# A decoder block in fp32: the self-attention stage makes its scores two groups ahead and orders ScalarE and VectorE anew within a slot

**Trace summary.** One profiled execution on the slowest core, in us unless ns is written; L12 is line 12 of the kernel. 1 busy time (PEld: TensorE's weight loads), 2 busy tenths in 40 slices (PEclk: granted clock), 3 DMA queues, 4 the chain that ended last, 5 costly groups with the idle time before them and its releaser, 6 DMA issues. The chain is left out here.

```text
span 3227.3 us, 50841 instructions
## 1 busy us (share of the span) xinstructions
PE 3018.3 (94%) x19312; PEld 2477.8 (77%) x19312; DVE 1646.6 (51%) x3608; ACT 1348.0 (42%) x2298; POOL 700.2 (22%) x721
## 2 busy tenths in 40 slices
PE   5889998978999999999999949999999999999997
PEld 4667777756788777778777738888888888888886
DVE  5888888873556556666566633333333333333321
ACT  5677777764555555555555511111111111111111
POOL 0000000011111221112121033243434343434332
PEclk9889999989999999999999969999999999999999
DMA  3011111123111111111111022141313131313122
GB/s 100 24 35 44 37 45 45 46 82 121 42 50 38 45 38 56 51 38 42 41 52 34 25 74 75 54 97 55 96 55 96 56 95 56 95 57 94 57 71 37
DMA packets 93875, 189.72 MB, mean 59 GB/s; under 512 B 17568, under 2 KB 27552, under 8 KB 91712
## 3 DMA queue, kind: packets, MB, share of 16 engines
q1 hardware_dynamic: 79168, 158.68, 16.1%
q0 software_dynamic: 14592, 29.43, 5.1%
HBM read 140.25 MB, written 47.82 MB: 58 GB/s over the span
## 5 line engine op out<-in xcount | busy, mean ns | idle before, releaser
L1777 ACT ACTIVATE f_hf<-f_h 128x448 f32<-128x448 f32 x256 | 139.4, 544 | 1014.1 <-PE f_h L1804 958.0
L1748 DVE CAST f_hh<-f_hf 128x448 fp32r<-128x448 f32 x256 | 105.9, 414 | 847.0 <-ACT f_hf L1777 822.0
L1819 PE MATMUL f_y<-f_w2h,f_hh 128*128 128x512 f32 x896 | 357.5, 399 | 0.0
L1819 PE MATMUL f_y<-f_w2h,f_hl 128*128 128x512 f32 x896 | 354.0, 395 | 0.0
L1819 PE MATMUL f_y<-f_w2l,f_hh 128*128 128x512 f32 x896 | 352.2, 393 | 0.0
L1707 POOL TENSOR_TENSOR f_w1l<-f_raw,f_w1h 128x512 fp32r<-128x512 f32 x128 | 182.4, 1425 | 778.6 <-DVE f_w1h L1731 778.5
L1396 ACT ACTIVATE c_s_sb<-c_s_sb,c_nmx 112x750 f32<-112x750 f32 x256 | 236.1, 922 | 159.6 <-DVE c_nmx L1239 156.6
L1388 ACT COPY c_pT<-psum 125x672 f32<-125x672 f32 x256 | 184.6, 721 | 224.3 <-PE psum L1496 223.2
L1804 PE MATMUL f_h<-f_xTh,f_w1h 128*128 128x448 f32 x1024 | 255.2, 371 | 2.9 <-DVE f_xTl L1736 1.4
L1496 PEld LDWEIGHTS psum<-a_ident,c_s_sb 112*125 112x125 f32 x1536 | 193.5, 189 | 79.9 <-issue 76.2
L1804 PE MATMUL f_h<-f_xTl,f_w1h 128*128 128x448 f32 x1024 | 250.7, 366 | 0.0
(11 more groups left out here) (252 smaller groups left out, 5766.6 us busy)
## 6 DMA issues: line engine op xcount, KB each, us to landing
f_raw<-in_w SPq DMA_DIRECT2D x128, 512.0 KB, 4.2
h_craw<-in_ctxT SPq DMA_DIRECT2D x16, 1125.0 KB, 5.1
a_x_in<-in_x SPq DMA_DIRECT2D x9, 896.0 KB, 5.5
a_xr<-in_x SPq DMA_DIRECT2D x8, 896.0 KB, 6.0
x_dram<-a_xr SPq DMA_DIRECT2D x8, 896.0 KB, 4.8
q_dram<-a_q SPq DMA_DIRECT2D x32, 224.0 KB, 5.4
h_q<-q_dram SPq DMA_DIRECT2D x16, 448.0 KB, 5.4
c_x<-x_dram SPq DMA_DIRECT2D x16, 448.0 KB, 4.9
```

The lines of the kernel that those rows point to most:

```text
L1748: dve.tensor_copy(hs[0][:, l % 2, c * HC:c * HC + HC], hf[:, c, :]).then_inc(h_hi, 1)
L1777: act.activation(hf[:, c, :], H[:, 0:HC], ACT.Gelu_apprx_tanh).then_inc(free, 1)
L1819: mm = pe.matmul(Y[t][:], hs[a][:, l % 2, 128 * t:128 * t + 128], w2s[b][:, l % NSLOT, :], start=j == 0 and q == 0, stop=last_of_expert(l) ...
```

**Starting point.**

| | before |
|---|---|
| median of three runs | 3229.51 us (3229.1 to 3232.17) |
| profiled execution, its own time | 3229.13 us |
| span of the profile | 3227.3 us |
| PE busy | 3018.3 us (94%) |
| DVE busy | 1646.6 us (51%) |
| ACT busy | 1348.0 us (42%) |
| POOL busy | 700.2 us (22%) |

**Reference program.**

```python
def rational_softmax(scores, eps=1e-6):
    num = 0.5 * (1.0 + scores * jax.lax.rsqrt(1.0 + scores * scores))
    return num / (jnp.sum(num, axis=-1, keepdims=True) + eps)

# x: (16, 224, 512), 16 heads of 32
qkv = layernorm(x) @ w_qkv.T
scores = einsum('bhtd,bhsd->bhts', q, k) * scale + alibi      # masked: -10000 where s > t
out = einsum('bhtd', rational_softmax(scores), v)
x = x + out @ w_out.T
x = x + cross_attention(layernorm(x), ctx_768, mask)           # 8 heads of 64, 750 keys
x = x + experts(layernorm(x))                                  # 8 experts, the best 2, capacity 896
```

**Modification.** Only the first stage is changed. In a slot TensorE now makes the values product first, then the first list of units, then the scores of the group two ahead, then the second list. ScalarE starts a slot with the reciprocal of the row sums and the first list's units, goes on with square and root of the group two ahead, the off-diagonal part of the next group, the square of the root (split off as `squares`), the high part of this slot's output, and ends with the second list's units. VectorE makes the output first; the old `numerator` is cut into `root_error` and `numerator`, with the low part of the output and the residuals placed between. The low and the high part of an output now belong to the slot that made it. PLAN moves Q, K and OUT units so that what the scores need is made a slot earlier, the start makes the scores of two groups and Q3, and the normalisation of `xr` is cut in two halves.

```diff
-    PLAN = {0: (["Q3", "T2c3"], ["OUT2", "OUT3"]),
-            1: (["K3"], ["V2", "V3", "T1c0"]),
+    PLAN = {0: (["K3", "T2c3"], ["OUT2", "OUT3"]),
+            1: (["V2", "V3", "T1c0"], []),
             2: (["Z0", "T1c1"], ["Z1"]),
             3: (["Z2", "T1c2"], []),
-            4: (["Z3", "T1c3"], ["OUT0"]),
-            5: (["Q0", "T2c0"], ["K0", "OUT1"]),
-            6: (["Q1", "T2c1"], ["K1", "V0"]),
-            7: (["V1", "T2c2"], ["Q2", "K2"])}
+            4: (["Z3", "T1c3"], ["OUT0", "OUT1"]),
+            5: (["Q0", "T2c0"], ["K0", "Q1"]),
+            6: (["K1", "T2c1"], ["V0", "Q2"]),
+            7: (["V1", "T2c2"], ["K2", "Q3"])}
...
-    START = ["T1c0", "T1c1", "T1c2", "T1c3", "Q0", "K0", "Q1", "K1", "V0", "V1", "Q2", "K2"]
+    START = ["T1c0", "T1c1", "T1c2", "T1c3", "Q0", "K0", "Q1", "K1", "V0", "V1", "Q2", "K2", "Q3"]
...
-        def numerator(i, n):
+        def root_error(i, n):
             dve.wait_ge(rr_made, i * NG + n + 1)
             dve.scalar_tensor_tensor(u_sb, u_sb, 1.0, q_sb, ALU.add, ALU.mult).then_inc(m_made, 1)
+
+        def numerator(i, n):
             dve.wait_ge(p_made, i * NG + n + 1)
...
@@ VectorE @@
         def body(i, kind):
             for s in range(NG):
-                late = [u for u in units(kind, s - 1, 1) if u[0] == "T"] if s > 0 else []
-                if s > 0:
-                    lo_of_output(i, s - 1)
-                elif kind != "first":
-                    lo_of_output(i - 1, NG - 1)
-                for unit in late:
-                    lo_of_transpose(i, kind, unit)
-                if has_step(kind, s + 1):
-                    product_signed(*step(i, s + 1))
-                    numerator(*step(i, s + 1))
+                for unit in units(kind, s - 1, 1) if s > 0 else ():
+                    if unit[0] == "T":
+                        lo_of_transpose(i, kind, unit)
+                output(i, s)
+                for unit in units(kind, s, 0):
+                    if unit[0] == "T":
+                        lo_of_transpose(i, kind, unit)
                 if s == 0 and kind in ("second", "mid"):
                     refine(0, i + 1)
                 if s == 1 and kind != "first":
                     refine(1, i - 1)
-                output(i, s)
-                for unit in units(kind, s, 0):
-                    if unit[0] == "T":
-                        lo_of_transpose(i, kind, unit)
-                for unit in units(kind, s, 1):
-                    if unit[:3] == "OUT":
-                        residual(i, kind, unit, i - 1 if unit in ("OUT2", "OUT3") else i)
+                outs = [u for u in units(kind, s, 1) if u[:3] == "OUT"]
+                if has_step(kind, s + 2):
+                    product_signed(*step(i, s + 2))
+                lo_of_output(i, s)
+                for unit in outs[:1]:
+                    residual(i, kind, unit, i - 1 if s == 0 else i)
+                if has_step(kind, s + 2):
+                    root_error(*step(i, s + 2))
+                for unit in outs[1:]:
+                    residual(i, kind, unit, i - 1 if s == 0 else i)
+                if has_step(kind, s + 2):
+                    numerator(*step(i, s + 2))
+                for unit in outs:
+                    residual_statistics(i, kind, unit)
...
@@ ScalarE @@
         def body(i, kind):
             for s in range(NG):
-                if s > 0:
-                    hi_of_output(i, s - 1)
-                elif kind != "first":
-                    hi_of_output(i - 1, NG - 1)
-                if has_step(kind, s + 1):
-                    roots(*step(i, s + 1))
+                reciprocal(i, s)
+                for unit in units(kind, s, 0):
+                    evacuate(i, kind, unit)
                 if s == 0 and kind in ("second", "mid"):
                     root_of(0, i + 1)
                 if s == 1 and kind != "first":
                     root_of(1, i - 1)
-                reciprocal(i, s)
-                for unit in units(kind, s, 0):
-                    evacuate(i, kind, unit)
-                late = units(kind, s, 1)
-                for unit in late[:1]:
-                    evacuate(i, kind, unit)
-                if s == 1 and kind in ("second", "mid"):
-                    normalise(0, i + 1, x_in, x_in)
-                if s == 2 and kind != "first":
-                    normalise(1, i - 1, xr, xn2)
+                if has_step(kind, s + 2):
+                    roots(*step(i, s + 2))
                 if has_step(kind, s + 1):
                     off_diagonal(*step(i, s + 1))
-                for unit in late[1:]:
+                if has_step(kind, s + 2):
+                    squares(*step(i, s + 2))
+                hi_of_output(i, s)
+                for unit in units(kind, s, 1):
                     evacuate(i, kind, unit)
+                if s == 0 and kind in ("second", "mid"):
+                    normalise(0, i + 1, x_in, x_in)
+                if s in (1, 2) and kind != "first":
+                    normalise(1, i - 1, xr, xn2, 2 * s - 2, 2 * s - 1)
...
@@ TensorE @@
         def body(i, kind):
             for s in range(NG):
-                if s == 1:
-                    made_before(i, kind)
-                if s == 2:
-                    made(i, kind, "Q3", "K3")
-                if s == 7 and kind != "last":
-                    made(i, kind, "Q0", "K0")
-                if has_step(kind, s + 1):
-                    scores(*step(i, s + 1))
                 if s == 4:
                     made(i, kind, "V2", "V3")
                 values(i, s)
                 for unit in units(kind, s, 0):
                     run(i, kind, unit)
+                if s == 0:
+                    made_before(i, kind)
+                if s == 1:
+                    made(i, kind, "K3")
+                if kind != "last" and s in (6, 7):
+                    made(i, kind, f"Q{s - 6}", f"K{s - 6}")
+                if has_step(kind, s + 2):
+                    scores(*step(i, s + 2))
                 if kind == "first" and s == 4:
                     pe.wait_ge(w_lo, KC + len(pieces))
                 for unit in units(kind, s, 1):
                     run(i, kind, unit)
```

More of the change, by code:

```diff
@@ L216, in self_attention @@
     o_hi, o_lo = sem("o_hi"), sem("o_lo")
-    PLAN = {0: (["Q3", "T2c3"], ["OUT2", "OUT3"]),
-            1: (["K3"], ["V2", "V3", "T1c0"]),
+    PLAN = {0: (["K3", "T2c3"], ["OUT2", "OUT3"]),
+            1: (["V2", "V3", "T1c0"], []),
             2: (["Z0", "T1c1"], ["Z1"]),
             3: (["Z2", "T1c2"], []),
-            4: (["Z3", "T1c3"], ["OUT0"]),
-            5: (["Q0", "T2c0"], ["K0", "OUT1"]),
-            6: (["Q1", "T2c1"], ["K1", "V0"]),
-            7: (["V1", "T2c2"], ["Q2", "K2"])}
-    PLAN_LAST = {0: (["Q3", "T2c3"], ["OUT2", "OUT3"]),
-                 1: (["K3"], ["V2", "V3"]),
+            4: (["Z3", "T1c3"], ["OUT0", "OUT1"]),
+            5: (["Q0", "T2c0"], ["K0", "Q1"]),
+            6: (["K1", "T2c1"], ["V0", "Q2"]),
+            7: (["V1", "T2c2"], ["K2", "Q3"])}
+    PLAN_LAST = {0: (["K3", "T2c3"], ["OUT2", "OUT3"]),
+                 1: (["V2"], ["V3"]),
                  2: (["Z0"], ["Z1"]),
                  3: (["Z2"], ["Z3"]),
-                 4: (["T2e0"], ["OUT0"]),
-                 5: (["T2e1"], ["OUT1"]),
+                 4: (["T2e0"], ["OUT0", "OUT1"]),
+                 5: (["T2e1"], []),
                  6: (["T2e2"], ["CK00", "CK01", "CK10"]),
@@ L518, in residual, with residual_statistics @@
             dve.tensor_tensor(xr[:, j, :], xr[:, j, :], gen[b][0:R, :], ALU.subtract).then_inc(gen_free[b], 1)
-            dve.wait_ge(gen_free[b], uses_before(i, kind, unit) + 1)
-            statistics(1, xr, j, stats_made[1])
+        def residual_statistics(i, kind, unit):
+            dve.wait_ge(gen_free[BANK[kind, unit]], uses_before(i, kind, unit) + 1)
+            statistics(1, xr, int(unit[3]), stats_made[1])
         def lo_of_weights(k):
@@ L546, in _ @@
         refine(0, 1)
+        root_error(0, 0)
         numerator(0, 0)
+        product_signed(0, 1)
+        root_error(0, 1)
+        numerator(0, 1)
         for n in range(4, len(pieces)):
@@ L584, in _ @@
         iterations(dve, body)
-        lo_of_output(NIT - 1, NG - 1)
-        residual(NIT + 1, "end", "OUT2", NIT - 1)
-        residual(NIT + 1, "end", "OUT3", NIT - 1)
+        for unit in ("OUT2", "OUT3"):
+            residual(NIT + 1, "end", unit, NIT - 1)
+            residual_statistics(NIT + 1, "end", unit)
         aggregate(1, stats_made[1], NIT)
@@ L597, in root_of, with normalise @@
             act.activation(rstd[half][:], mv[half][:, :, 1], ACT.Abs_reciprocal_sqrt, bias=eps[0:R, 0:1]).then_inc(root_made[half], 1)
-        def normalise(half, n, src, dst):
+        def normalise(half, n, src, dst, *js):
             act.wait_ge(rstd_made[half], n + 1)
-            for j in range(TPI):
+            for j in js or range(TPI):
```

(31 more changed lines are left out.)

**Forecast.** The first stage was taken to set the end, bound by TensorE in heavy slots and a cycle in light ones. Seven iterations giving 42 us plus 2 us in the last made 44 us: 3185 us, range 3167 to 3209.

**Outcome.** Slower: a run takes 1.0% more time than it did.

| | before | after |
|---|---|---|
| median of the timed runs | 3230.69 us (3229.1 to 3232.17) | 3264.01 us (3261.77 to 3266.04) |
| ratio to before, 95% interval | | 1.0103 (1.0086 to 1.0121) |
| span of the profile | 3227.3 us | 3260.4 us |
| ACT held for a DMA ahead of a Z unit, 300 to 600 us | 4.3 us | 18.8 us |

The account below looks back on a forecast made before the run.

Parts of the forecast that it names:

- TensorE limits the heavy slots, a cycle limits the light ones: First stage: TensorE busy all 10 us in heavy slots; in light slots a square-to-square cycle of 9.93 us, TensorE busy 6.99.
- The numerators are ready a slot early, so TensorE can run ahead through the light slots: Light slots of the first stage: scores two groups ahead give numerators a slot early, so TensorE need not wait for them.
- The moved evacuations and products are the same work: First stage: the moved evacuations and Q, K products were taken as the same work; no cost was given for them.
- Scores two ahead break the cycle: Light slots: scores two groups ahead break the cycle of square, root, VectorE steps, output and high part, 9.93 us between squares.
- 6 us of idle time and 1 us of clock recovered in an iteration: First-stage iteration of some 82 us: 6 of about 7.9 us idle TensorE time recovered, plus 1 us for the clock.
- About 0.5 us of wait in a slot for VectorE's low part behind the squares: VectorE in each slot: estimated 0.5 us wait for the late high part, bringing its 68 us an iteration near 72 us.
- The strongest way to the other side, 3267 us: ScalarE empties second-half banks late: 0.9 us more in each of 64 slots, less 20 us gained; slower had chance 0.07.

**Why the prediction was wrong.**

The forecast was 3185 us, faster by 44 us; the measured ratio was 1.0103 (1.0086 to 1.0121), slower by 33 us.

The main cause of the loss is two waits that come from ScalarE's new order, each worth about 25 us. Together they cost 57 us, against 24 us that the rest of the change gains. First, the change cut the normalisation of `xr` in two and put its second half at the very end of slot two. The DMA queue's program waits for it before it reloads `xr`, and the store of Z0 stands behind that reload, so the queue was released 3.5 us into slot three, where the kernel before released it 0.3 us ahead of that slot. ScalarE then waited 6.0 to 6.6 us in each middle iteration (1.3 to 1.6 us in three of the five before) until it could write Z2 over the stored half, and TensorE stood 9.1 us ahead of slot four. With the store moved ahead of the reload the ratio fell to 1.0021 (1.0011 to 1.0031); with the normalisation in one piece again, and the queue untouched, to 1.0018 (1.0009 to 1.0028). Second, ScalarE now takes the off-diagonal part of the next group behind the square and root of the group two ahead, and in slots where TensorE has no unit behind the scores it stood 3.35 us for scores that it did not need. With the off-diagonal part first, and the store left as in the change, the ratio was 1.0025 (1.0015 to 1.0034), and with this and the moved store together 0.9927 (0.9908 to 0.9945), that is faster than the kernel before.

Point by point:

- *TensorE limits the heavy slots, a cycle limits the light ones.* Right. After the change a window in the heavy slots has TensorE busy 10.00 of 10 us, as before, and in the middle iterations all waits ahead of the values product stand in slots two to four.
- *The numerators are ready a slot early, so TensorE can run ahead through the light slots.* This is the step that failed. The values product needs two halves of a numerator. VectorE's half was a slot early; ScalarE's half, the off-diagonal part, was queued behind the roots of the scores just made, so it was as late as if nothing had been made ahead: TensorE stood 3.35 us, and 0.52 us with the off-diagonal part first. The order of the calls in ScalarE's body said so, and I read it only for the banks. The product has a third operand that was not a slot early either, the output of the group before, which VectorE reads from the PSUM tile that the product overwrites. With both waits gone it held TensorE 2.1 us ahead of slot three and 1.6 to 3.1 us ahead of slot four.
- *The moved evacuations and products are the same work.* This put their move at nothing, and it is the other step that failed. The work was the same, the order wasn't. I didn't follow what waits for the end of the split normalisation, which the prediction does not name: the DMA queue, and behind it a store. That cost 26 us. The kernel before already showed the edge of it, ScalarE held 1.38 us by that store.
- *Scores two ahead break the cycle.* They only shorten it. With the store moved and the off-diagonal part first, two squares of light slots stand 8.4 us apart instead of 9.9 us, since there is one buffer `u_sb` and the square of the next group waits for the numerator that reads it. With VectorE's low part taken out of that cycle the distance was 7.98 us. Slot three, with one Z unit and one transpose, gives TensorE 5.3 us of work up to the end of its scores and nothing behind them, so TensorE still waits there.
- *6 us of idle time and 1 us of clock recovered in an iteration.* With both waits removed an iteration took 82.1 us instead of 84.5 us (the forecast took it as 82): 2.4 us. The gain over the kernel before was then 0.73%, 24 us, about half of the 44 us forecast.
- *About 0.5 us of wait in a slot for VectorE's low part behind the squares.* Near: 0.39 us each, 10.2 us in 26 waits over 300 us.
- *The strongest way to the other side, 3267 us.* Its time was met within 3 us by luck, its mechanism wasn't there: it put 0.9 us for late banks into each of 64 slots. No wait of TensorE for a bank shows in the waits of its matmuls over 300 to 600 us, the heavy slots five to seven of the fifth iteration took 31.5 us against 31.3 us before, and moving one store, which changes no bank, gave back 26 us of the 33.

What each wait cost also holds some clock. After the idle stretch of 9.1 us, in a window with a granted clock of 0.61, the first values matmuls took 0.98 us as a group; a slot earlier, in a window granted 1.00, the same group took 0.59 us.

The Trainium skill, "TensorE: Matmul & The Clock Gate", section "Architectural detail: the array is 16× 32×32, not 1× 128×128", says that ScalarE's queue is strictly first in, first out. The trace agrees: with its scores ready since 444.67 us, ScalarE made their square at 450.28 us, behind the writing of Z2 that the store held up.

**What to carry to other kernels.**

When work is made ahead, list every operand that its consumer waits for, and for each the engine and the place in that engine's order; the look-ahead is that of the latest one, and a single scratch buffer keeps a cycle as long as one pass through it. When an operation moves later, ask what else waits for its semaphore, the DMA queue above all: a queue's program is an order too, and a transfer that is ready can stand behind one that isn't. A short wait in the profile before (here 1.38 us for a store) marks a place without slack: here the store left 3.8 us later in its slot, and all of that was added to the wait.

**What was unexpected of the hardware.**

Nothing in the runs needed a new property of the chip. The size of the drop in clock after one long wait is worth noting: in the 10 us in which TensorE had 1.25 us of work the granted clock was 0.61, and in the next window, with TensorE busy all 10 us, it was 0.87, before it came back to 1.00.
